# Shorter edges of a token, scan and expert kernel: first chain by tile, shared expert loads, reordered loads

### What is the reference?

```python
def _mamba_fwd(x, norm_w, W_in, conv_w, conv_b, W_x, W_dt, b_dt, A, D, W_out):
    u = x * rsqrt(mean(x * x)) * norm_w
    xc, z = split(u @ W_in.T)
    xs = silu(conv(xc) + conv_b)                      # 4 taps along time, per channel
    dt_lr, Bm, Cm = split(xs @ W_x.T)
    dt = softplus(dt_lr @ W_dt.T + b_dt)
    h_t = exp(dt * A) * h_(t-1) + dt * Bm * xs        # the scan: 256 steps, 16 states
    y = sum(h_t * Cm) + xs * D
    return (y * silu(z)) @ W_out.T + x

def _forward(hidden_states, sim_matrix, gates, q_proj, k_proj, v_proj, o_proj):
    logits = l2norm(x) @ l2norm(sim_matrix) - sigmoid(gates)
    w = routing_weights(logits)                       # masked softmax over the 16 experts
    q, k, v = (sum_e(w[:, e] * (x @ p[e])) for p in (q_proj, k_proj, v_proj))
    ao = softmax(causal(q @ k.T / sqrt(H))) @ v
    return sum_e((w[:, e] * ao) @ o_proj[e])

h = token_stage(x)                                    # 16 batches, 256 tokens, width 512
h = h + _mamba_fwd(layernorm(h), ...)
h = h + _forward(layernorm(h), ...)
```

### What was edited?

- Up to the first scan: the similarity operations are spread over later steps; the fourth weight tile of the first input projection has a place of its own (`spare`) and is loaded at the start; SiLU waits for each convolved tile and the projection on `w_x` for each SiLU; the last operations on the step size go by half of the channels, and the first decays wait for their half alone.
- Splits: 8 of the 32 half experts are split ahead of batch 0 as before, 16 in batch 0 (24 before), and 8 in batch 1.
- The drain: batch 14 alone works on experts 0 to 5, then batches 14 and 15 share each load of experts 6 to 15, then batch 15 works on experts 0 to 5. `TAIL_AT` sets the steps.
- The output part: the q, k and v of batch 0 are loaded ahead of the output weights, and the first three experts' weights are split between the operations of batch 0's head.

```diff
@@ -392,6 +392,9 @@
     SPLIT_EARLY = ((19, 21, 23, 25), (0, 2, 4, 8))
+    ALONE = 6
+    TAIL_AT = (2, 5, 6, 8, 9, 9, 11, 13, 17, 22, 25, 26, 29, 29)
+    SPLIT_MID = 16
@@ -449,6 +452,7 @@
         ones = y[:, 0, 0:P]
+        spare = gate[:].rearrange("p i t -> p (i t)")[:, 0:KC * 2 * P]
         yg = sb("la_yg", [P, DI, T])
@@ -563,6 +567,21 @@
+        LAST, BEFORE = BATCH - 1, BATCH - 2
+        alone = [(BEFORE, g) for g in range(PER_STEP[QS] + PER_STEP[QS + 1], TJ * ALONE)]
+        joint = [(m, TJ * e + j) for e in range(ALONE, E) for m in (BEFORE, LAST) for j in range(TJ)]
+        rest = [(LAST, g) for g in range(TJ * ALONE)]
+        drained = alone + joint + rest
+        tail = {}
+        for n, (m, g) in enumerate(drained):
+            if n < len(TAIL_AT):
+                at = TAIL_AT[n]
+            else:
+                at = TAIL_AT[-1] + 1 + (n - len(TAIL_AT)) // TJ
+            tail.setdefault((BATCH + at // STEPS, at % STEPS), []).append((m, g))
+        assert max(tail) < (BATCH + 1, STEPS - 1)
+        stored_at = next(at for at in sorted(tail) if (LAST, 0) in tail[at])
+
         def real(m):
@@ -582,10 +601,42 @@
+        def slot_of(m, slot):
+            return m % 2 if isinstance(m, int) else slot
+
+        def both(m, g):
+            return isinstance(m, int) and m in (BEFORE, LAST) and g >= TJ * ALONE
+
+        def place(m, g):
+
+            if both(m, g):
+                return GROUPS * BEFORE + TJ * ALONE + 2 * (g - TJ * ALONE) - g % TJ + (TJ if m == LAST else 0)
+            if isinstance(m, int) and m == LAST:
+                return GROUPS * BATCH - TJ * ALONE + g
+            return GROUPS * m + g
+
+        def first_of(m):
+            return TJ * ALONE if isinstance(m, int) and m == LAST else 0
+
+        def last_of(m, e):
+            g = TJ * e + TJ - 1
+            return place(LAST, g) if both(m, g) else place(m, g)
+
+        def load_then(m, g):
+
+            e = g // TJ + 2
+            if g % TJ < TJ - 1 or both(m, g) and m == BEFORE:
+                return []
+            if both(m, g):
+                return [(BEFORE, e) if e < E else (LAST, e - E)]
+            return [(m, e)] if e < (ALONE if isinstance(m, int) and m == LAST else E) else []
+
         def groups_at(b, s):
...
                 b, s = b - 1, s + STEPS
+            if isinstance(b, int) and b >= BATCH:
+                return tail.get((b, s), [])
             m = b - 1 if s >= QS else b - 2
@@ -609,9 +660,21 @@
-        split_steps = ([(-2, s) for s in SPLIT_EARLY[0]] + [(-1, s) for s in SPLIT_EARLY[1]])
+        split_steps = ([(-2, s) for s in SPLIT_EARLY[0]] + [(-1, s) for s in SPLIT_EARLY[1]]
+                       + [(0, i * STEPS // SPLIT_MID) for i in range(SPLIT_MID)])
         late = 2 * E - len(split_steps)
-        split_steps += [(0, i * STEPS // late) for i in range(late)]
+        four_slots = len(split_steps) - SPLIT_MID // 6
+        split_steps += [(1, i * (QS - 2) // late) for i in range(late)]
+        raw_slot = [h % 4 if h < four_slots else 2 + h % 2 for h in range(2 * E)]
+        raw_turn = [raw_slot[:h].count(raw_slot[h]) for h in range(2 * E)]
+
+        def raw_before(h):
+
+            return max((n for n in range(h) if raw_slot[n] == raw_slot[h]), default=None)
+
+        def raw_after(h):
+
+            return [n for n in range(2 * E) if raw_before(n) == h]
@@ -649,7 +713,8 @@
             def load_x(m, k):
-                sp.dma_start(ring[:, (8 + k) % RING].rearrange("p (k n) -> p k n", k=KC),
+                place = spare if first(m, 0) and k == 3 else ring[:, (8 + k) % RING]
+                sp.dma_start(place.rearrange("p (k n) -> p k n", k=KC),
                              w_in_v[:, :, 2 * k * P:2 * (k + 1) * P]).then_inc(x_w[k], 16)
@@ -773,7 +841,7 @@
                         load_x(1, 3)
-                    if s == X_AT[0] + 2 and real(b + 2) and not first(b, -1):
+                    if s == X_AT[0] + 2 and real(b + 2) and not first(b, -1) and not first(b, -2):
                         sp.wait_ge(x_filled, 4 * (b + 2) + 1)
@@ -785,13 +853,15 @@
                         load_c(b + 1, 1 - slot, 0)
-                    if s == QS - 2 and real(b - 1):
+                    if s == QS - 2 and real(b - 1) and not first(b, BATCH):
                         load_expert(b - 1, 0)
...
                     for m, g in groups_at(b, s):
-                        if g % TJ == TJ - 1 and g < GROUPS - TJ * 2:
-                            load_expert(m, g // TJ + 2)
-                    if s == QS + 1 and real(b - 2):
+                        for following in load_then(m, g):
+                            load_expert(*following)
+                    if isinstance(b, int) and (b, s) == stored_at:
+                        store_qkv(BEFORE, BEFORE % 2)
+                    if s == QS + 1 and real(b - 2) and not first(b, BATCH):
                         store_qkv(b - 2, slot)
@@ -805,6 +875,7 @@
             sp.dma_start(w_dt[:], io["w_dt"]).then_inc(weights, 16)
+            load_x(0, 3)
             for h in range(4):
@@ -1036,10 +1108,13 @@
             def silu_x(m):
-                act.wait_ge(conv_step, CONV_OPS * (m + 1))
                 after(act, y_begun, 2 * m)
...
                 for i in range(DI):
+                    if first(m, 0) and i % 2 == 0:
+                        act.wait_ge(conv_step, CONV_OPS // 4 * (i // 2 + 1))
+                    elif i == 0:
+                        act.wait_ge(conv_step, CONV_OPS * (m + 1))
                     A.activation(xs[:, i], t1[:, i], ACT.Silu, bias=conv_b[:, i:i + 1]).then_inc(xs_ready, 1)
@@ -1215,14 +1291,20 @@
-            def similarity():
+            def square_similarity():
                 dve.wait_ge(small, 16 * SMALL)
                 V.tensor_tensor(sim_sq[:], sim[:], sim[:], ALU.mult).then_inc(sim_step, 1)
+
+            def clear_similarity():
                 dve.wait_ge(sim_summed, 1)
                 V.tensor_scalar(sim_rn[:], ps_q[:, 0, 0:E], 1e-24, None, ALU.max).then_inc(sim_step, 1)
+
+            def scale_similarity():
                 dve.wait_ge(sim_norm, 1)
...
                                 ALU.mult).then_inc(sim_step, 1)
+
+            def place_similarity_rest():
                 dve.wait_ge(sim_norm, 2)
@@ -1270,15 +1352,15 @@
                 e, j = g // TJ, g % TJ
-                if g == 0:
+                if g == first_of(m):
                     dve.wait_ge(w_ready, TJ * (m + 1))
                     after(dve, qkv_stored, 16 * (m - 1))
-                dve.wait_ge(mixed, GROUPS * m + g + 1)
-                if e == 0:
-                    V.tensor_scalar(qkv[:, slot, j], ps_q[:, g % 2, 0:W3], wl[:, slot, j, 0:1], None, ALU.mult)\
+                dve.wait_ge(mixed, place(m, g) + 1)
+                if e == first_of(m) // TJ:
+                    V.tensor_scalar(qkv[:, slot, j], ps_q[:, g % 2, 0:W3], wl[:, slot, j, e:e + 1], None, ALU.mult)\
                         .then_inc(added, 1)
                     return
-                dve.wait_ge(added, GROUPS * m + g - 1)
+                dve.wait_ge(added, place(m, (g - TJ) % GROUPS) + 1)
                 V.scalar_tensor_tensor(qkv[:, slot, j], ps_q[:, g % 2, 0:W3], wl[:, slot, j, e:e + 1], qkv[:, slot, j],
@@ -1396,38 +1478,44 @@
-            def first_steps():
-
-                whole = [v.rearrange("p i t -> p (i t)") for v in (dt[:, 0], t1[:], log1p[:], t2[:], xs[:])]
-                step, exponential, log, rest, x = whole
+            def first_round(half):
+                ch = slice(half * HALF, (half + 1) * HALF)
                 dve.wait_ge(soft_one, 1)
-                V.tensor_tensor(step, exponential, step, ALU.subtract).then_inc(soft_corr, 2)
+                V.tensor_tensor(dt[:, 0, ch], t1[:, ch], dt[:, 0, ch], ALU.subtract).then_inc(soft_corr, 1)
+
+            def first_steps(half):
+
+                ch = slice(half * HALF, (half + 1) * HALF)
+                step, log, rest, x = dt[:, 0, ch], log1p[:, ch], t2[:, ch], xs[:, ch]
                 dve.wait_ge(soft_log, 1)
-                dve.wait_ge(soft_corr, 2)
-                V.tensor_tensor(step, step, log, ALU.add).then_inc(soft_corr, 2)
-                dve.wait_ge(soft_corr, 4)
-                V.tensor_tensor(step, rest, step, ALU.add).then_inc(dt_ready, 2)
-                dve.wait_ge(dt_ready, 2)
-                V.tensor_tensor(rest, step, x, ALU.mult).then_inc(dtx_ready, 2)
+                dve.wait_ge(soft_corr, half + 2)
+                V.tensor_tensor(step, step, log, ALU.add).then_inc(soft_corr, 1)
+                dve.wait_ge(soft_corr, half + 3)
+                V.tensor_tensor(step, rest, step, ALU.add).then_inc(dt_ready, 1)
+                dve.wait_ge(dt_ready, half + 1)
+                V.tensor_tensor(rest, step, x, ALU.mult).then_inc(dtx_ready, 1)
...
                     ready = groups_at(b, s - 1)
-                    if first(b, -2) and s == NORM_AT + 2:
-                        similarity()
+                    if first(b, -2):
```

(110 more changed lines are left out.)

### Where does the old version spend its time?

The page is one execution under the profiler, slowest core; times in us unless marked ns, Lnnn a source line. Parts: engine busy times, 40 slices in busy tenths (PEclk is TensorE's granted clock), DMA queues, the critical chain, the costliest instruction groups (busy, mean ns, idle before and its releaser), DMA issues. The chain is left out here.

```text
span 3393.4 us, 56467 instructions
## 1 busy us (share of the span) xinstructions
PE 3026.8 (89%) x17449; PEld 2662.7 (78%) x17449; DVE 2813.2 (83%) x3262; ACT 2360.6 (70%) x4689; POOL 1962.7 (58%) x1204
## 2 busy tenths in 40 slices
PE   2546677999999999999999999999999988699998
PEld 2545556899898989898998989898988877577776
DVE  8926789999999999989999999989999842277776
ACT  5737988978788887969787888879797710133333
POOL 0024887676776767676767767676668530033333
PEclk9776888999999999999999999999999999799999
DMA  1263643666666666666666676666657577601111
GB/s 40 63 212 130 231 146 99 221 244 220 233 216 247 228 214 248 231 227 221 242 215 241 208 252 223 213 240 228 236 207 262 203 253 282 229 35 68 51 51 57
DMA packets 234494, 650.47 MB, mean 192 GB/s; under 512 B 18784, under 2 KB 110176, under 8 KB 233568
## 3 DMA queue, kind: packets, MB, share of 16 engines
q1 hardware_dynamic: 234208, 646.98, 54.1%
HBM read 590.03 MB, written 56.89 MB: 191 GB/s over the span
## 5 line engine op out<-in xcount | busy, mean ns | idle before, releaser
L851 POOL TENSOR_TENSOR la_y<-la_y,la_z 128x1024 f32<-128x1024 f32 x512 | 1231.0, 2407 | 682.4 <-DVE la_z L1266 674.8
L1256 DVE TENSOR_TENSOR_SCAN la_ps_d<-la_da,la_ps_d 128x1024 f32<-128x1024 f32 x512 | 1170.3, 2286 | 89.6 <-PE la_ps_d L1482 49.4
L1009 ACT ACTIVATE la_da<-la_dt,la_a 128x255 f32<-128x255 f32 x2048 | 870.1, 503 | 0.6
L999 ACT ACTIVATE la_dts<-la_dtx_t,la_bc_tok 128x512 f32<-128x512 f32 x1024 | 683.1, 720 | 56.3 <-PE la_ps_d L1482 48.1
L1266 DVE TENSOR_TENSOR la_z<-la_ps_d,la_c_all 128x1024 f32<-128x1024 f32 x512 | 623.0, 1217 | 28.3 <-POOL la_y L851 11.0
L1482 PE MATMUL la_ps_d<-la_ident,la_dts 128*128 128x128 f32 x4096 | 552.4, 280 | 88.8 <-DVE la_z L1266 40.9
L1482 PEld LDWEIGHTS la_ps_d<-la_ident,la_dts 128*128 128x128 f32 x4096 | 486.0, 144 | 155.3 <-issue 93.0
L1506 PE MATMUL la_ps_p<-la_u_t,la_ring 128*128 128x256 f32 x2048 | 500.5, 394 | 21.5 <-DVE la_t L1295 8.4
L1497 PE MATMUL la_ps_q<-la_e_hi,la_x_hi 128*128 128x384 f32 x2048 | 484.9, 358 | 37.6 <-DMA la_e_lo<-wlo_scratch 27.3
L1506 PEld LDWEIGHTS la_ps_p<-la_u_t,la_ring 128*128 128x128 f32 x2048 | 394.2, 198 | 73.1 <-issue 17.9
L1282 DVE SCALAR_TENSOR_TENSOR la_qkv<-la_ps_q,la_wl,la_qkv 128x384 f32<-128x384 f32 x480 | 289.6, 603 | 186.3 <-PE la_ps_q L1497 184.9
(11 more groups left out here) (264 smaller groups left out, 3463.8 us busy)
## 6 DMA issues: line engine op xcount, KB each, us to landing
la_e_hi<-whi_scratch SPq DMA_DIRECT2D x256, 768.0 KB, 4.3
la_e_lo<-wlo_scratch SPq DMA_DIRECT2D x256, 768.0 KB, 5.9
la_ring<-in_w_in SPq DMA_DIRECT2D x128, 512.0 KB, 4.1
la_c_all<-c_scratch SPq DMA_DIRECT2D x128, 256.0 KB, 4.6
la_ring<-in_w_out SPq DMA_DIRECT2D x64, 512.0 KB, 5.5
whi_scratch<-la_e_hi SPq DMA_DIRECT2D x32, 384.0 KB, 2.3
wlo_scratch<-la_e_lo SPq DMA_DIRECT2D x32, 384.0 KB, 3.4
ff_h<-h_scratch SPq DMA_DIRECT2D x17, 512.0 KB, 3.7
```

The source lines that it names most:

```text
L851: G.tensor_tensor(y[:, ch], y[:, ch], z[:, s % 2], ALU.add).then_inc(y_added, 1)
L999: A.activation(dts[:, t % 2, j], dtx_t[:, j, half * HP:(half + 1) * HP], ACT.Copy, scale=bc_tok[:, slot, j, n:n + 1]).then_inc(dts_ready, 1)
L1009: A.activation(da[:, t % DA_SLOTS, i, 1:T], dt[:, slot, c, 1:T], ACT.Exp, scale=a_w[:, c, n:n + 1])\
L1256: V.tensor_tensor_scan(ps_d[:, s % 2], da[:, s % DA_SLOTS].rearrange("p i t -> p (i t)"), ps_d[:, s % 2], 0.0, ALU.mult, ALU.add).then_inc ...
```

### How long did it take before?

| | before |
|---|---|
| median of 3 runs | 3397.3 us |
| the profiled execution, its own time | 3395.21 us |
| its span | 3393.4 us |
| PE busy | 3026.8 us (89%) |
| VectorE (DVE) busy | 2813.2 us (83%) |
| ScalarE (ACT) busy | 2360.6 us (70%) |
| GpSimd (POOL) busy | 1962.7 us (58%) |
| granted clock of TensorE, mean | 0.955 |
| first projection matmul of the layer part | 211.17 us |
| first scan | 280.22 us |
| store of the last batch's q, k and v | 2932.74 us |
| first expert product of the output part | 2963.39 us |

### What was predicted before the run?

Waits in four successive stretches (first chain, batch 0's ScalarE, the drain's expert loads, the output part's loads) were taken as the bound: 17 + 3 + 29 + 12 = 61 us, less a few for clock, 3338 us, 8 in 10 between 3323 and 3356.

### Faster or slower?

The edit saved 1.6% of the run time.

The kernel takes 3339.98 us after the change (median of 4 runs) and took 3396.48 us before (4 runs): the ratio is 0.9841, 95% interval 0.9824 to 0.9859, so 54 us less by the ratio and 56.5 us by the medians. The profiled execution took 3339.85 us, its span is 3338.1 us, the mean granted clock 0.959.

A forecast was written before the change was run, and what follows sets the result against it.

The forecast's parts named there:

- The first chain: Up to the first scan: similarity, fourth tile's load, SiLU and step-size waits shrink, 18 us, less 1 for later weight loads.
- Six of the eight SiLUs: Before the first scan: six SiLUs run early, so the 16 matmuls on la_xs start about 4.4 us sooner.
- The splits: Batch 0: eight fewer splits of 0.84 us give at most 6.7 us there; 3 us after batch 1's part.
- batch 1 pays only a part: Batches 0 and 1: batch 1 pays part of the at most 6.7 us gained in batch 0, leaving 3 us.
- The drain: Batches 14 and 15: forty groups sharing ten loads run at 2.1 us each, 25 us less; qkv results 29 us sooner.
- the last twelve groups: End of the drain: the last 12 groups stay at the pace of loads, 2.7 us a group.
- The drain's first stretch: Before batch 15's output projection and routing: fewer groups, both end earlier; only 14 cover routing, PE may idle some us.
- The rival that ended slower: Batch 15's routing, beside 14 groups instead of 30, idles PE some 70 us: 3405 us; chance of slower 0.02.
- The output part: Output part's start: batch 0's projections loaded first give 11 us, weights split in gaps about 1 more: 12 us.
- A few us for a lower clock: Whole kernel: a few us lost to a lower granted clock after PE's new idle time.

### Why was the prediction right in its sum, and where its terms were off?

The main cause of the measured gain is that waits at the three edges of the pipeline were removed: PE's waits for the similarity, a weight tile and whole tensors ahead of the first scan (18 us with that part alone), its waits for expert loads in the drain (22 us with the sharing alone), and its wait for batch 0's q, k and v (14 us with that part alone). These three and the splits alone (3 us, not to be told from 0) add up to 57 us by their ratios; the whole change gave 54 us by the ratio and 56.5 us by the medians. The parts lie one after the other, and the steady batches between them took over no part of the gain: the 7.7 us that they took less in one pair of traces lie within the 10 us over which eight traces of that same code spread.

- **The first chain.** Forecast: 17 us, from the timeline's waits: 6.7 us for the similarity, 3.3 us for the fourth tile's load, 4.4 us for the SiLUs, 3.5 us for the step size by halves, 1 us given back. Measured: 18 us alone; in the trace after the change 6.5, 3.7, 3.6 and 3.0 us at the same four points, 16.8 us. Right in every size, but one step came about in another way. Six of the eight SiLUs were to run early; none did, since ScalarE had two splits and a table load to do before the first, which starts 3.9 us after the fourth tile's last matmul (3.7 us before the change). The gain there comes from the matmuls behind the SiLUs: they wait for one of them instead of eight, which brings their start 2.4 us forward beyond what the earlier points gave, and they take 5.38 us in place of 6.52. That the size came out near 4.4 us is partly luck.
- **The splits.** Forecast: 3 us, since eight splits of 0.84 us leave batch 0 and batch 1 pays only a part. Measured alone: batch 0 shorter by 6.2 us, batch 1 longer by 6.9 us, the time within its noise. The step that failed is that batch 1 pays only a part: over eight traces, with and without the moved splits, batches 0 to 2 take 464 to 467 us together. The step was argued from ScalarE's load in batch 0 alone; ScalarE is as busy in batch 1 (145.7 of 160 us) where that batch has no split.
- **The drain.** Forecast: 29 us. That loads set the pace was right: with tiny loads for batch 15 in the kernel before, its groups took 2.08 us each, where four traces with full loads have 2.7 to 3.0 us, and the time fell by 23 us; in the shared stretch of the new kernel PE is busy 79.10 of 79.10 us at 2.08 us a group. The term was too large: 22 us measured. One mis-sized piece is the last twelve groups, the ones with loads of their own, put at the old pace of 2.7 us, which ran at 3.03 us (36.4 us): 4 us more. With tiny loads there they ran at PE's pace and the kernel took 3329.0 us. Each load starts when the expert two before it is done, so one expert's 4.2 us of PE time stand against a landing time of 7.1 us after the change (median of the low parts from issue; 5.8 us before). An estimate from these: half of 4.2 + 7.1 us and some 0.7 us of issue time is 6.0 us an expert; the trace has 6.07.
- **The drain's first stretch** is the other piece, from the last scan's start to batch 15's first weighted sum. The 29 us forecast, taken from the drain of the trace before (190.8 us), leave 50 us for it, beside 79 us of shared groups and 32 us for the last twelve; it took 59.8 us, 10 us more. Its 14 groups and 32 output matmuls fill 43 us of PE at full pace (14 x 2.08 us and 32 x 0.43 us). Of the other 17 us the trace has 8.4 us as idle time of PE: 3.0 us for one expert load, 1.9 us for the gated scan output, 3.5 us for the chain through normalization and routing. In the remaining 8.6 us PE is busy, with 22 small matmuls of that chain (some 3 us) and at a granted clock of 0.94. The forecast said that PE may idle some us there and put no number to it. These 10 and 4 us are counted against the trace before, which happened to hold the shortest of four old drains; against their mean, 195.7 us, the miss is the 7 us that the runs show.
- **The rival that ended slower,** 70 us of idle PE while batch 15's routing runs, did not come about: PE idles 8.4 us in that stretch. With two of the products' sums between its steps, the routing's chain of small VectorE operations took 5.9 us (2770.35 to 2776.23) where it had taken 18.7 us (2813.83 to 2832.53) with seven between them, each after a wait for PE.
- **The output part.** Forecast: 11 us from loading batch 0's q, k and v first and 1 us from splitting weights in the gaps. Measured in the trace: 11.6 us and 0.9 us up to the first product; with this part alone the kernel took 14 us less. Right. What it gives behind the first product, 1 us or so, is not clear of the spread between traces. The three splits of output weights fit in the gaps of the head's chain.
- **A few us for a lower clock** were set aside. PE does meet the lower clock after the remaining waits: the granted clock is 0.91 in the last twelve groups, where waits of 1.5 and 2.0 us came before four matmuls that took 1.53 us in place of 0.97. The Trainium skill, page "TensorE: Matmul & The Clock Gate", section "Loop structure matters more than you think", says that a long wait for a DMA between every matmul makes PE go cold. The trace agrees in kind: here the waits are 1.0 to 2.4 us and stand between groups of 24 matmuls, and the clock fell after two of the five. The old drain met the lower clock too (0.94 in two of seven stretches of the trace before, 0.89 over 30 us in another trace), and the mean granted clock of the whole kernel went from 0.955 to 0.959, so no net loss is seen. What this term was worth by itself was not tried.

The total was met (3338 us forecast, 3340 us measured) because the overestimates of the splits and the drain (3 and 7 us) were in part offset by the output part (2 us more), the chain (1 us more) and the few us set aside for the clock. That they come this close to cancelling is luck; the structure of the forecast, parts that lie one after the other and add up, is not.

### What carries over to other kernels?

Once a steady pipeline is full, look at its edges with the timeline: each wait for a whole tensor, for the last item of a queue of loads, or for work that nobody needs yet is paid in full there, and gains of such parts add up. Where two buffers alternate, compare the compute of one item with the time from issue to landing: below it, let one load serve two consumers, as ten of sixteen experts do here. The Trainium skill, page "DMA: Bandwidth & Descriptors", section "Rules for kernel authors", says to issue a load early, compute, and wait late. Here 4.2 us of compute ahead was too little for a landing time of 7.1 us, which cost 11 us in six pairs of loads, and 8.3 us ahead was enough. Moving work from one stage to the next did not pay here, where the engine that does it is as busy in the next stage.

### What did the runs show of the hardware?

- The same code in the steady batches took between 1986.9 and 1997.0 us over eight traces, and the same drain between 190.8 and 201.0 us. The slowest of these drains had granted clocks of 0.94, 0.89 and 0.94 in three of its seven stretches, the shortest 0.94 in two of seven. A term read from one pair of traces can be off by 10 us of drain; only runs of the part alone settled it.
- The second load of a pair, 768 KB each, landed in 5.8 us (median) while thirteen pairs streamed at 276 GB/s, and in 7.1 us while fewer bytes moved, six pairs at 206 GB/s, at the drain's end. Why a lighter stream lands later was not tried.
